# Layer norm by halves across stage bounds, and expert blocks ordered by token half, in an eight-stage decoder kernel

## The edit

- A class `HalfNorm` does the norm of one half of the tokens, step by step. Four stages (the first two expert stages and the second and fourth attention) do the norm of half 0 for the stage behind them (`early`), between their own last units; the four stages behind them (second attention, 512-wide experts, rotary attention, last experts) do only that of half 1 (`second`), between their first units. Where the rotary attention follows, the early norm ends with the scaled half and makes no parts.
- The expert stages take their first 3 blocks, and where an early norm follows their last 6, half by half: all of half 0, then all of half 1. Their first add_y comes at unit 6, and add_y then follows its project by three units. Weights have 8 split slots and 3 raw buffers, the spread rows 8 buffers. The logits come after unit 2 (after unit 0 in the first expert stage), `turn_weights` after unit 4 (unit 2).
- The low-rank stage starts a block when two of its four weight quarters are split, and waits for the third before the second of its products.

The core of the diff (the parts on ScalarE, GpSimd and SyncE follow the same order):

```diff
+class HalfNorm:
+    def __init__(self, k, name, half, bank, cen, sq):
+        self.half, self.bank, self.cen, self.sq = half, bank, cen, sq
+        self.cols = slice(half * HALF, (half + 1) * HALF)
+        self.var, self.rstd = k.var[:, 4 * half:4 * half + 4], k.rstd[:, 4 * half:4 * half + 4]
+        (self.mean_ready, self.centred, self.squared, self.var_ready, self.var_copied, self.rstd_ready,
+         self.row_ready, self.normed, self.hi_ready, self.lo_ready) = (
+            k.sem(f"{name}_{n}") for n in ("mean_ready", "centred", "squared", "var_ready", "var_copied", "rstd_ready",
+                                           "row_ready", "normed", "hi_ready", "lo_ready"))
+    def means(self, pe, k):
+        for c in range(CH):
+            last = pe.matmul(self.bank, k.mean_w[:, :], k.x[:, c, self.cols], start=(c == 0), stop=(c == CH - 1))
+        last.then_inc(self.mean_ready, 1)
+    def centre(self, dve, k):
+        dve.wait_ge(self.mean_ready, 1)
+        dve.tensor_tensor(self.cen, k.x[:, :, self.cols], self.bank.unsqueeze(1).to_broadcast([P, CH, HALF]),
+                          ALU.subtract).then_inc(self.centred, 1)
+    def squares(self, act):
+        act.wait_ge(self.centred, 1)
+        act.activation(self.sq, self.cen, ACT.Square).then_inc(self.squared, 1)
+    def variances(self, pe, k):
+        pe.wait_ge(self.squared, 1)
+        for t in range(4):
+            for c in range(CH):
+                last = pe.matmul(self.bank[:, t:t + 1], self.sq[:, c, t * P:(t + 1) * P], k.mean_w[:, 0:1],
+                                 start=(c == 0), stop=(c == CH - 1))
+        last.then_inc(self.var_ready, 1)
+    def eps(self, dve):
+        dve.wait_ge(self.var_ready, 1)
+        dve.tensor_scalar(self.var, self.bank[:, 0:4], 1e-5, None, ALU.add).then_inc(self.var_copied, 1)
+    def roots(self, pool, k):
+        pool.wait_ge(self.var_copied, 1)
+        pool.tensor_tensor(self.rstd, self.var, k.minus_half[:, :].to_broadcast([P, 4]), ALU.pow)\
+            .then_inc(self.rstd_ready, 1)
+    def rows(self, pe, k):
+        pe.wait_ge(self.rstd_ready, 1)
+        for t in range(4):
+            last = pe.transpose(self.bank[:, t * P:(t + 1) * P], self.rstd[:, t:t + 1].to_broadcast([P, P]),
+                                k.ident[:, :])
+        last.then_inc(self.row_ready, 1)
+    def scale(self, dve):
+        dve.wait_ge(self.squared, 1)
+        dve.wait_ge(self.row_ready, 1)
+        dve.tensor_tensor(self.cen, self.cen, self.bank.unsqueeze(1).to_broadcast([P, CH, HALF]), ALU.mult)\
+            .then_inc(self.normed, 1)
+    def high(self, act, k):
+        act.wait_ge(self.normed, 1)
+        act.activation(k.h_hi[:, :, self.cols], self.cen, ACT.Copy).then_inc(self.hi_ready, 1)
+    def low(self, dve, k):
+        dve.wait_ge(self.hi_ready, 1)
+        dve.tensor_tensor(k.h_lo[:, :, self.cols], self.cen, f32(k.h_hi[:, :, self.cols]), ALU.subtract)\
+            .then_inc(self.lo_ready, 1)
...
-def ffn_phase(k, tag, kind, widths, shared, blocks, gate, weights, router, bias):
+def ffn_phase(k, tag, kind, widths, shared, blocks, gate, weights, router, bias, begun, following):
...
+    RAWS, SLOTS, RING, FILLS, HEAD = 3, 8, 6, 8, 3
+    tail = 6 if following else 1
     units = 2 * blocks
-    weighted = [fill_of[j // 2] is not None for j in range(units)]
+    order = [(b, half) for half in range(2) for b in range(HEAD)]
+    order += [(b, half) for b in range(HEAD, blocks - tail) for half in range(2)]
+    order += [(b, half) for half in range(2) for b in range(blocks - tail, blocks)]
+    first_of, last_of = [order.index((b, 0)) for b in range(blocks)], [order.index((b, 1)) for b in range(blocks)]
+    half_end = [order.index((blocks - 1, half)) for half in range(2)]
+    weighted = [fill_of[b] is not None for b, _ in order]
+    apart = 4 if begun else 2
+    logits_at = 2 if begun else 0
+    def done(n):
+        return 0 if n < 6 else (1, 3, 5)[n - 6] if n < 9 else min(units, n - 2)
...
+    def banks_free(j):
+        return 0 if j == apart else j - 1 if j == apart + 1 else j
...
-    raw = [k.sb(f"{tag}_raw{s}", [P, BLOCK], F32) for s in range(2)]
-    w_hi = [k.sb(f"{tag}_w_hi{s}", [P, BLOCK], F32R) for s in range(2)]
-    w_lo = [k.sb(f"{tag}_w_lo{s}", [P, BLOCK], F32R) for s in range(2)]
+        return max(j for j in range(units) if fill_of[order[j][0]] == fill)
+    def split_at(b):
+        return max(first_of[b] - 4, 1)
+    for b in range(SLOTS, blocks):
+        assert done(split_at(b) - 2) > last_of[b - SLOTS]
+    raw = [k.sb(f"{tag}_raw{s}", [P, BLOCK], F32) for s in range(RAWS)]
+    w_hi = [k.sb(f"{tag}_w_hi{s}", [P, BLOCK], F32R) for s in range(SLOTS)]
+    w_lo = [k.sb(f"{tag}_w_lo{s}", [P, BLOCK], F32R) for s in range(SLOTS)]
     silu = [k.sb(f"{tag}_silu{s}", [P, HALF], F32) for s in range(2)]
-    gated = [k.sb(f"{tag}_gated{s}", [P, HALF], F32) for s in range(2)]
-    act32 = [k.sb(f"{tag}_act32{s}", [P, HALF], F32) for s in range(2)]
-    a_hi = [k.sb(f"{tag}_a_hi{s}", [P, HALF], F32R) for s in range(2)]
-    a_lo = [k.sb(f"{tag}_a_lo{s}", [P, HALF], F32R) for s in range(2)]
+    gated = [k.sb(f"{tag}_gated{s}", [P, HALF], F32) for s in range(RING)]
+    act32 = [k.sb(f"{tag}_act32{s}", [P, HALF], F32) for s in range(3)]
+    a_hi = [k.sb(f"{tag}_a_hi{s}", [P, HALF], F32R) for s in range(3)]
+    a_lo = [k.sb(f"{tag}_a_lo{s}", [P, HALF], F32R) for s in range(3)]
...
             def project(j):
-                b, half = j // 2, j % 2
+                b, half = order[j]
                 cols = slice(half * HALF, (half + 1) * HALF)
                 pe.wait_ge(w_hi_ready, b + 1)
                 pe.wait_ge(w_lo_ready, b + 1)
-                if j < 2:
-                    pe.wait_ge(k.h_hi_ready, half + 1)
-                    pe.wait_ge(k.h_lo_ready, half + 1)
+                if b == 0:
+                    tokens(half)
                 for out, at, ready, free in ((g_ps(j), 0, g_ready, silu_ready), (u_ps(j), D, u_ready, gated_ready)):
-                    if j > 1:
-                        pe.wait_ge(free, j)
+                    need(pe, free, banks_free(j))
                     for c in range(CH):
                         w = slice(at + c * P, at + (c + 1) * P)
-                        last = mm3(pe, out[:, :], w_hi[b % 2][:, w], w_lo[b % 2][:, w], k.h_hi[:, c, cols],
+                        last = mm3(pe, out[:, :], w_hi[b % SLOTS][:, w], w_lo[b % SLOTS][:, w], k.h_hi[:, c, cols],
                                    k.h_lo[:, c, cols], c == 0, c == CH - 1)
                     last.then_inc(ready, 1)
-            def route():
-                pe.wait_ge(router_hi, 1)
-                pe.wait_ge(router_lo, 1)
-                for t in range(TILES):
+            def logits(half):
+                if half == 0:
+                    pe.wait_ge(router_hi, 1)
+                    pe.wait_ge(router_lo, 1)
+                tokens(half)
+                for t in range(4 * half, 4 * half + 4):
                     cols = slice(t * P, (t + 1) * P)
                     for c in range(CH):
                         last = mm3(pe, f.logits[:, t, :], k.h_hi[:, c, cols], k.h_lo[:, c, cols], rw_hi[:, c, :],
                                    rw_lo[:, c, :], c == 0, c == CH - 1)
-                last.then_inc(f.logits_ready, 1)
+                if half == 1:
+                    last.then_inc(f.logits_ready, 1)
...
-            for j in range(units):
-                project(j)
-                if j == 1:
-                    route()
+            if begun:
+                second.means(pe, k)
+                logits(0)
+            else:
+                norm_tensor(pe, k)
+            for n in range(units + 3):
+                if n < units:
+                    project(n)
+                if begun and n == 0:
+                    second.variances(pe, k)
+                if begun and n == 1:
+                    second.rows(pe, k)
+                if n == logits_at:
+                    if not begun:
+                        logits(0)
+                    logits(1)
+                if n == apart:
+                    turn_weights()
+                if n == 6:
                     clear_y(0)
-                    if shared:
-                        add_y(0)
-                elif j == 2:
-                    turn_weights()
                     clear_y(1)
-                    if not shared:
-                        add_y(0)
-                    add_y(1)
-                elif j > 2:
-                    add_y(j - 1)
-            add_y(units - 1)
+                for m in range(done(n - 1), done(n)):
+                    add_y(m)
+                if following and n == half_end[0] + 4:
+                    pe.wait_ge(k.x_ready, CH)
+                    early.means(pe, k)
+                if following and n == half_end[0] + 5:
+                    early.variances(pe, k)
+                if following and n == half_end[0] + 6:
+                    early.rows(pe, k)
...
+            if begun:
```

(164 more changed lines are left out.)

203 lines of the change are left out of this document (113 added, 90 removed).

## The program it belongs to

```python
x = x + jnp.tanh(g_xattn[0]) * _L0_xattn_ref(_layernorm(x), fside_BxS2xS2_0, ctx_1024)  # quantized experts
x = x + jnp.tanh(g_ffn[0])   * _L0_ffn_ref(_layernorm(x), ...)     # 16 experts of 128, 4 chosen, + shared 128
x = x + jnp.tanh(g_xattn[1]) * _L1_xattn_ref(_layernorm(x), ctx_1024, ...)  # 16 heads, normed q and k
x = x + jnp.tanh(g_ffn[1])   * _L1_ffn_ref(_layernorm(x), ...)     # 8 experts of 512, 2 chosen
x = x + jnp.tanh(g_xattn[2]) * _L2_xattn_ref(_layernorm(x), ctx_1024, ...)  # rotary, 32 heads
x = x + jnp.tanh(g_ffn[2])   * _L2_ffn_ref(_layernorm(x), ...)     # low-rank experts on a shared net
x = x + jnp.tanh(g_xattn[3]) * _L3_xattn_ref(_layernorm(x), ctx_1024, mask_BxS2_bf1, ...)  # 16 heads
x = x + jnp.tanh(g_ffn[3])   * _L3_ffn_ref(_layernorm(x), ...)     # 16 experts of 176, 4 chosen, + shared 352

def _layernorm(x, axis=-1, eps=1e-05):
    m = jnp.mean(x, axis=axis, keepdims=True)
    v = jnp.var(x, axis=axis, keepdims=True)
    return (x - m) / jnp.sqrt(v + eps)

def _L1_ffn_ref(...):   # the three routed nets have this form
    h0 = jnp.einsum('bsd,edm->bsem', x, w0_kernel)
    h1 = jnp.einsum('bsd,edm->bsem', x, w1_kernel)
    inter = jax.nn.silu(h0) * h1
    return jnp.einsum('bse,bsem,emd->bsd', combine, inter, wo_kernel)
```

## Where the time went without the edit

| | |
|---|---|
| median of 3 (lowest to highest) | 1946.82 us (1940.46 to 1947.01) |
| the profiled execution's own time | 1947.65 us |
| its span | 1945.9 us |
| TensorE matmul busy | 1724.9 us (89%) |
| VectorE busy | 1181.4 us (61%) |
| ScalarE busy | 824.7 us (42%) |
| GpSimd busy | 437.1 us (22%) |
| mean granted TensorE clock | 0.906 |

### Its profile

The page is one execution under the profiler, slowest core; times in us unless marked ns, Lnnn a source line. Parts: engine busy times, 40 slices in busy tenths (PEclk is TensorE's granted clock), DMA queues, the critical chain, the costliest instruction groups (busy, mean ns, idle before and its releaser), DMA issues. The chain is left out here.

```text
span 1945.9 us, 28348 instructions
## 1 busy us (share of the span) xinstructions
PE 1724.9 (89%) x9708; PEld 1401.4 (72%) x9708; DVE 1181.4 (61%) x2390; ACT 824.7 (42%) x1727; POOL 437.1 (22%) x345
## 2 busy tenths in 40 slices
PE   4479998999998999999878877799979999889997
PEld 3357876999997788887544445577769999768886
DVE  4653555888885354444565524866568888654444
ACT  1223335776775333333334441323226666433332
POOL 0011215545452112221300001155620000012221
PEclk7568998999998899999866766999999999879999
DMA  2003314000000112110100001001011000013331
GB/s 81 1 25 107 114 57 131 1 2 2 2 2 26 36 60 71 60 64 26 50 4 3 4 4 55 9 25 33 17 68 64 2 2 2 26 55 109 114 114 60
DMA packets 26589, 81.86 MB, mean 42 GB/s; under 512 B 4906, under 2 KB 5802, under 8 KB 25684
## 3 DMA queue, kind: packets, MB, share of 16 engines
q1 hardware_dynamic: 25732, 78.90, 12.8%
q10 hardware_dynamic: 720, 1.18, 0.2%
HBM read 78.58 MB, written 1.48 MB: 41 GB/s over the span
## 5 line engine op out<-in xcount | busy, mean ns | idle before, releaser
L569 POOL TENSOR_TENSOR f_w_lo<-f_raw,f_w_hi 128x768 fp32r<-128x768 f32 x74 | 137.4, 1857 | 825.7 <-ACT f_w_hi L509 825.7
L78 PE MATMUL psum<-h_hi,f_w_hi 128*128 128x512 f32 x592 | 240.2, 406 | 7.8 <-DVE h_lo L198 7.8
L80 PE MATMUL psum<-h_lo,f_w_hi 128*128 128x512 f32 x592 | 237.6, 401 | 0.0
L79 PE MATMUL psum<-h_hi,f_w_lo 128*128 128x512 f32 x592 | 237.2, 401 | 0.0
L586 DVE TENSOR_TENSOR f_gated<-f_silu,psum 128x512 f32<-128x512 f32 x148 | 101.7, 687 | 217.6 <-PE psum L80 217.6
L524 ACT ACTIVATE f_a_hi<-f_act 128x512 fp32r<-128x512 f32 x142 | 89.8, 632 | 326.0 <-DVE f_act L595 326.0
L600 DVE TENSOR_TENSOR f_a_lo<-f_act,f_a_hi 128x512 fp32r<-128x512 f32 x142 | 98.5, 693 | 99.1 <-ACT f_a_hi L524 99.1
L78 PEld LDWEIGHTS psum<-h_hi,f_w_hi 128*128 128x128 f32 x592 | 114.5, 193 | 35.1 <-issue 9.2
L80 PEld LDWEIGHTS psum<-h_lo,f_w_hi 128*128 128x128 f32 x592 | 113.8, 192 | 28.6
L79 PEld LDWEIGHTS psum<-h_hi,f_w_lo 128*128 128x128 f32 x592 | 113.9, 192 | 27.6
L78 PE MATMUL psum<-f_a_hi,f_w_hi 128*128 128x512 f32 x296 | 122.8, 415 | 7.8 <-DVE f_a_lo L600 7.8
(11 more groups left out here) (379 smaller groups left out, 4654.6 us busy)
## 6 DMA issues: line engine op xcount, KB each, us to landing
f_raw<-in_f_w SPq DMA_DIRECT2D x74, 384.0 KB, 3.1
f_spread<-f_stored_rows SPq DMA_DIRECT2D x31, 512.0 KB, 4.7
x_raw<-in_x_w SPq DMA_DIRECT2D x8, 768.0 KB, 4.4
l_raw<-in_l_w SPq DMA_DIRECT2D x14, 384.0 KB, 3.1
x_raw<-in_x_w SPq DMA_DIRECT2D x8, 640.0 KB, 4.3
f_spread<-f_stored_rows SPq DMA_DIRECT2D x4, 448.0 KB, 4.4
f_spread<-f_stored_rows SPq DMA_DIRECT2D x4, 384.0 KB, 3.9
f_spread<-f_stored_rows SPq DMA_DIRECT2D x4, 320.0 KB, 4.2
```

What stands on the lines that cost most here:

```text
L78: pe.matmul(out, w_hi, v_hi, start=first, stop=False)
L79: pe.matmul(out, w_lo, v_hi, start=False, stop=False)
L80: return pe.matmul(out, w_hi, v_lo, start=False, stop=last)
L569: pool.tensor_tensor(w_lo[b % 2][:, :], raw[b % 2][:, :], f32(w_hi[b % 2][:, :]), ALU.subtract)\
```

## Forecast, written ahead of the run

TensorE was taken to bound the kernel away from the stage starts, where idle time and low clock could be won. Gains summed to 37 us, less 4 for tails, net 33: 1914 us, range 1896 to 1932.

## Measured

The kernel now needs 1.1% more time.

The changed kernel takes 1964.92 us (median of 5, 1957.91 to 1974.09) against 1944.1 us for the kernel before in the runs beside it: a ratio of 1.0109, with a 95% interval of 1.0074 to 1.0144. It is slower by about 1.1%. The profiled execution took 1974.09 us, with a span of 1971.5 us.

The account below looks back on a forecast made before the run.

Parts of the forecast that it names:

- That floor is untouched.: Away from stage starts: TensorE stays fully busy at 232.6 ns a matmul, and no matmul goes away.
- the other terms of the forecast: Stage gains besides low-rank: last stage 13, 512-wide 10, second attention 5, rope 4, first experts 4 us.
- The strongest way to a slower kernel: Early-norm passes ahead of gate_up stall each tail by 10 us, starts return only 30: 1957 us; slower given 0.05.
- The low-rank stage, forecast at 1 us: Low-rank stage: a gain of 1 us.
- The last stage, forecast at 13 us: Last expert stage: 8 us from an earlier first projection, 5 from filling the routing wait and a faster-draining tail.
- the 512-wide one, at 10: 512-wide expert stage, idle 2.55 of 5 us in one stretch: a shorter routing gains 10 us.
- The second attention, forecast at 5 us: Second attention stage's start: half a norm less gains 5 us, since its weights still have to land.
- a price of 1 us for each tail: Tails of four stages: the early norm's added VectorE and ScalarE passes cost about 1 us each, 4 in all.
- The rotary stage and the first experts, forecast at 4 us each: Rope gains 4 us; the first expert stage, whose norm stays, gains 4 by routing one projection earlier.

## Looking back

### Why the prediction was wrong

**The main cause.** The change put ScalarE's split of the next weight block ahead of `f_a_hi`, the high part of a unit's activations. GpSimd's low part of the weights (`f_w_lo`, 1.85 us) thereby runs beside VectorE's low part of the activations, `f_a_lo`, which reads both its inputs from SBUF and is held until GpSimd is done: 1.93 us in place of 0.69, in all 169.3 us in place of 98.5. In the new order `gate_up`, the product that frees the PSUM bank of up, stands right behind it on VectorE, without the 1.39 us of room that it had, and TensorE's next up matmuls wait for that. Such a wait costs some 0.5 us: in 190 us of the 512-wide stage, with 24 splits, 52 matmuls of 232.6 ns, or 12.1 us, were lost. With nothing but the split put back behind `f_a_hi`, the kernel went from a ratio of 1.0109 to 0.9968 of the kernel before, 27 us; with nothing but `gate_up` moved ahead of `f_a_lo`, to 0.997. By an estimate from the timelines, `gate_up` began 1.97 us later, counted from the unit's silu, than with the split put back: 1.24 us were the hold, and 0.73 us were ScalarE, whose `f_a_hi` came later behind the split. No run separates these two. The Trainium skill, "SBUF — State Buffer", section "Who interferes with whom", says that a VectorE instruction with two SBUF inputs contends with a GpSimd instruction that reads SBUF, and that the order of issue decides which of the two blocks. The traces agree: `f_a_lo`, and with the split put back the product with the routing weight (`f_act`), took up to 1.93 and 1.98 us where they began beside GpSimd; `f_gated`, with one input in PSUM, took 0.69 us.

**"That floor is untouched."** This is the step that failed. The prediction took 232.6 ns a matmul in the middle of the expert stages as given, since no matmul was added, and looked only at starts and tails. Measured were 765 matmuls in 190 us of the 512-wide stage, where that rate gives 817. The floor held only while the other engines kept their places: TensorE had been fed on time because GpSimd's split fell behind `f_a_lo`. The order on ScalarE, two lines swapped, took that away, together with the new place of `gate_up` right behind `f_a_lo`.

This is not all of the miss. The forecast was a gain of 33 us; with the split put back the kernel gained about 6 (0.9968), and the low-rank part alone gains 11.5. So the other terms of the forecast, 36 us less 4 for the tails, came to nothing or a little less.

The strongest way to a slower kernel that it named, early norms that hold up `gate_up` in the tails, had the right victim and the wrong cause: without the norm by halves the kernel was as slow, 1.0103. That the measured 1964.92 us lie near the 1957 us of that way is luck.

**The low-rank stage, forecast at 1 us.** Mis-sized, and the prediction gave no reason for its 1 us. Alone, this part took the kernel to 0.9941, about 11.5 us. The wait for a third quarter that the first product does not need stood at the start of block after block, 1.3 us in one that the timeline shows; the waits of this kind in the stage came to 9.5 us in 6 cases, and to none with this part alone added.

**The last stage, forecast at 13 us, and the 512-wide one, at 10.** Right in direction, about half in size at best: with the split put back 258.1 went to 253.2 and 309.3 to 303.5 us, by one profile each; with `gate_up` moved ahead instead, the last stage took 257.8 and the 512-wide one 303.8. Without the norm by halves, the split put back, they took 256.2 and 305.0, so that 4.3 of the 512-wide stage's 5.8 us and 1.9 of the last stage's 4.9 come from the order of the units. The first projection did come about 8 us into the last stage (7.9, with the split put back), in place of 16.4. But the routing does not start that much earlier: its logits need half 1 too, and TensorE took up its result 40.4 us into the stage in place of 44.3. TensorE waited 7.5 us for it, where it had waited 6.8, and 2.9 us more at the first add_y, all of which had been put off until then. For the 512-wide stage the prediction read 2.55 us of idle time, between 626 and 631 us, as if a shorter routing could win them. They lie before the first expert matmul (628.55 us), at the end of the norm; TensorE's two waits for the routing's result, 11.9 us in all, were in the first and the last expert stage.

**The second attention, forecast at 5 us, and a price of 1 us for each tail.** Wrong in sign. With the split put back the second attention took 329.0 us in place of 319.7, and the fourth 256.5 in place of 247.1; without the norm by halves the same kernel has 319.0 and 250.9. At the second attention's start nothing was gained: the first product with `x_vo_hi` began 54.8 us into the stage with the split put back and 54.2 in the kernel before. In its tail the early norm shows in busy time by stretch, first the kernel before, then the one with the split put back:

```profile
core 0: us, PE busy (x) PEld busy (x) DVE busy (x) ACT busy (x) POOL busy (x), PEclk, DMA share, GB/s
590.00:600.00 10.00, 10.00 (x90) 10.00 (x89) 8.76 (x29) 7.41 (x23) 2.09 (x3) 1.00 0.01 2
600.00:611.00 11.00, 9.32 (x74) 8.55 (x73) 6.28 (x17) 4.74 (x13) 0.00 (x0) 1.00 0.00 0
```

```profile
600.00:605.00 5.00, 3.89 (x35) 3.69 (x32) 3.46 (x11) 3.67 (x9) 0.70 (x1) 1.00 0.01 3
605.00:608.00 3.00, 2.80 (x22) 2.83 (x22) 2.58 (x9) 1.55 (x6) 0.69 (x1) 0.87 0.00 0
608.00:614.00 6.00, 6.00 (x29) 6.00 (x29) 2.50 (x8) 2.07 (x6) 0.00 (x0) 0.50 0.00 1
```

The tail of the kernel before runs at the full clock here. With the early norm TensorE idles for 1.1 us behind the wide VectorE and ScalarE passes, does 2.3 us of variances, and then its granted clock is 0.50, the lower of its two levels, for 6 us. What the norm by halves costs the two attention stages, 10.0 us in the one and 5.6 in the other (against the kernel without it), is more than the 1.5 and 3.0 us that it wins the stages behind them. That is read from single profiles; by medians of the whole kernel the norm by halves lies between nothing and a loss of some 9 us.

**The rotary stage and the first experts, forecast at 4 us each.** Not seen. The rotary stage took 258.8 us in place of 257.1 in the changed kernel, and it varies by more than that by itself (below). The first expert stage, which now also does a half norm for the stage behind it, took 193.6 us in place of 190.3 with the split put back, and 189.1 without the norm by halves.

### What to carry to other kernels

A full TensorE in the middle of a stage is a fact about the places of all engines, not a floor: when a change moves an operation on a helper engine, ask what now runs beside what, above all VectorE instructions with both inputs in SBUF beside GpSimd (1.93 us in place of 0.69 here). Look for one instruction whose longest time has grown while its shape has not, and put whatever feeds the bottleneck ahead of it in the engine's order. Work that is moved from a stage's start into the tail of the stage ahead has a price there: here it was 5.6 to 10 us in place of the 1 us forecast. And look at how many parts of a split weight block a wait really needs; that was the one part of this change with a clear gain of its own, 0.9941.

### What the runs showed that was not expected

The rotary stage has no fixed time. With the same code for it, the kernel before took 257.1 us there and the changed one without the norm by halves 242.1 us. Busy time by stretch of the kernel before, then of the other:

```profile
core 0: us, PE busy (x) PEld busy (x) DVE busy (x) ACT busy (x) POOL busy (x), PEclk, DMA share, GB/s
922.74:1179.80 257.06, 204.37 (x1312) 117.77 (x1313) 135.55 (x162) 96.61 (x118) 21.94 (x18) 0.72 0.04 13
```

```profile
941.16:1183.28 242.12, 187.05 (x1313) 109.13 (x1313) 135.86 (x162) 96.70 (x118) 21.95 (x18) 0.80 0.04 13
```

VectorE, ScalarE and GpSimd do the same work in both; TensorE is granted a mean clock of 0.72 in the one and 0.80 in the other; why is open. These 15 us, 0.8% of the kernel, are more than most single effects here, so that profiles of two executions are better compared by stage than by span.

Here a short wait cost TensorE more than its idle time: behind a 0.31 us wait the next matmul began 0.70 us after the one before, 0.47 later than without. The missing 0.16 us are overlap: a matmul shows 0.39 us of busy time, and without a wait the next begins after 0.23. The 17.6 us of waits for `f_gated` in the list went with a loss of 27 us.
